# A preln decoder on one core: the second attention core turns its own queries and values, and the first projection starts with the loading

## The chip, the cores and the metric

The kernel runs on one core of one Trainium2 chip. Its time is the device time of one execution in microseconds, the median of three runs. TensorE (PE) multiplies, and its weight loads (PEld) overlap with it; VectorE (DVE), ScalarE (ACT) and GpSimd (POOL) work on elements; SyncE (SP) issues the transfers. All engines run their own instruction streams and meet through semaphores.

## The reference

Six blocks follow one another on x of 128 sequences x 64 tokens x 128 features (8192 tokens). Only the first two are touched by the change, and the third by what it needs cleared:

```python
x = x + _L0_attn_ref(_layernorm(x), Wq, Wk, Wv, Wo, rel_emb)     # 16 heads of 8, relative bias
x = x + _L0_xattn_ref(_layernorm(x), ctx_1024, ctx_1024)         # no weights at all
x = x + _L0_ffn_ref(_layernorm(x), ...)                          # 8 experts, top 2
x = x + _L1_attn_ref(...); x = x + _L1_xattn_ref(..., mask); x = x + _L1_ffn_ref(...)
```

`_layernorm(x)` is (x - mean) / sqrt(var + 1e-5) over the 128 features, without scale or shift. `_L0_xattn_ref` takes the normalized x itself as queries and the context itself as keys and values; its output is added to x without a projection.

## The kernel before

x stays in SBUF as 64 tiles of 128 tokens (`g.x`); a chunk is 4 tiles (`PER_CHUNK`), so there are 16 chunks. The work is a row of blocks. Each is a `with nc.Block()` with one function per engine, and at its end all engines meet in a barrier. The blocks that matter here, in order:

- `start_block` (L177): SyncE loads x in 8 pieces and the constants; VectorE measures each tile (`bn_stats`, L215), then `moments` makes mean and variance of all 64 tiles at once, ScalarE takes the root (L207), VectorE the reciprocal (L223).
- `project_block(..., by_place=True)` (L263): per chunk VectorE normalizes four tiles (L329), TensorE transposes them (L392), ScalarE keeps the result in `attn_kt` (L365), TensorE multiplies by Wq (L398), ScalarE copies the product twice: in an order scattered by place (`place_qi`, L368) and straight (`attn_qt`, L371). SyncE loads Wq and issues three transfers that clear the rows of the experts' scratch in DRAM (`rows_to_experts`, L304), each 2560 KB, from one zero row of 512 B in SBUF that is read again and again.
- `bias_block`: relative bias, keys and values of the first attention.
- `core_block("core0", wo=..., bias=True, ahead=True)`: the first attention's core. While it runs, SyncE loads the context over the keys that are used up (`attn_kt`), and two pieces of the context in an order for values (`g.turned`, L791).
- `norm_block("norm1")`: `moments`, root (L251), reciprocal (L246).
- `project_block("proj1")`: here VectorE normalizes two tiles of each chunk and ScalarE two (L348), TensorE transposes, ScalarE keeps them in `attn_qt` as queries (L362), VectorE transposes the context into the values `attn_v` in blocks (L336); GpSimd clears a tile of 128x5120 (L312), and SyncE clears the last wave's rows from it (L298) and waits for that before the block may end.
- `core_block("core1")`: the second attention's core.

In `core_block` every engine runs through the 64 tiles by steps. In step k TensorE subtracts the maximum of tile k (the shift, `p_s` with `spread`, L965), makes the scores of tile k+2 (`p_s` with `kst` and `qm`, L997), and the product with values of tile k-1 (`p_o`, L1015). VectorE takes the maximum of tile k+2 (L858, L871) and divides the output of tile k-1 (L880, L891); GpSimd spreads the maximum (L813) and, in the second core, adds the output to x (L827); ScalarE takes the exponential (L905) and lays out keys (L922) and queries (L932) for two tiles in turn. SyncE loads the values of a group of two tiles by four transfers (`vb`, L782). `sweep` writes the first and last steps out and puts the middle into a loop of 12 steps. `p_o` has one bank in the first core and two in the second (`outs`).

## Time and profile before

| | us |
|---|---|
| median of 3 runs | 1880.92 (1868.2 to 1881.33) |
| the profiled execution | 1871.88 |
| its span, first to last instruction | 1870.1 |
| TensorE busy in the span | 1504.5 (80%) |
| VectorE busy | 1076.0 (58%) |
| ScalarE busy | 1046.8 (56%) |
| GpSimd busy | 551.8 (30%) |

All times below count from the span's start. A row of the timeline is: start us, length us, engine, line, operation, output<-input, number of instructions merged into the row, and in brackets the idle time before it with what ended it. SPq is SyncE's queue of DMA issues, and its length is that of the issues, not of the transfers. A row by stage (windows) is: stretch, its length, busy us and instructions of PE, PEld, DVE, ACT and POOL, the granted TensorE clock as a share of full speed, the DMA engines' busy share, and GB/s.

### The profile page before, as it was taken

What the parts mean: (1) busy time and instruction counts of PE and PEld (TensorE: products, weight loads), DVE (VectorE), ACT (ScalarE), POOL (GpSimd) and SP (SyncE); (2) the same over time, 40 slices, a digit from 0 to 9 for tenths busy, and PEclk for the clock granted to TensorE, in tenths of its full rate; (3) what the DMA queues carried; (4) which work ended last, traced back from release to release, by engine and by line L of the source; (5) the groups of instructions that cost most, each with busy time, mean ns of one, the idle gap of its engine ahead of it and who ended that gap; (6) DMA issues with size and microseconds to landing.
All of it is one profiled execution on the core that took longest, in us unless ns stands there. A gap on an engine that the chain in (4) does not pass through costs nothing. (4 is left out here: it accounts for less than half of the span.)

```text
span 1870.1 us, 45556 instructions
## 1 busy us (share of the span) xinstructions
PE 1504.5 (80%) x16501; PEld 1166.6 (62%) x16502; DVE 1076.0 (58%) x2866; ACT 1046.8 (56%) x2089; POOL 551.8 (30%) x570
## 2 busy tenths in 40 slices
PE   4899599996799971413837397799999989999898
PEld 2688477775677750223827386566666568887576
DVE  6233288887677760301413165899875557676863
ACT  4433398995788740001615276567774566665485
POOL 0000033331355537572152402554111034343000
PEclk9999799997899975555959698899999999999899
DMA  7599978772211131111423243110000322121101
GB/s 253 139 243 239 242 193 226 194 207 71 94 31 26 28 141 63 35 52 37 113 59 106 65 112 98 32 29 18 1 1 3 86 62 62 58 59 42 46 23 68
DMA packets 181225, 170.96 MB, mean 91 GB/s; under 512 B 22128, under 2 KB 167024, under 8 KB 177904
## 3 DMA queue, kind: packets, MB, share of 16 engines
q1 hardware_dynamic: 172912, 152.56, 29.1%
q0 software_dynamic: 8192, 16.79, 3.0%
q8 instruction: 76, 1.25, 0.3%
q14 instruction: 45, 0.37, 0.1%
HBM read 88.02 MB, written 67.11 MB: 83 GB/s over the span
## 5 line engine op out<-in xcount | busy, mean ns | idle before, releaser
L813 POOL TENSOR_TENSOR core_spread<-core_top,g_delta 128x512 bf16<-128x512 bf16 x192 | 200.4, 1044 | 364.8 <-DVE core_top L871 310.6
L858 DVE TRANSPOSE_TENSOR_REDUCE core_top<-core_p_s 128x32 bf16<-128x1024 f32 x192 | 240.0, 1250 | 113.9 <-PE core_p_s L997 111.2
L905 ACT ACTIVATE core_prob<-core_p_s 128x1024 f32<-128x1024 f32 x192 | 196.7, 1024 | 104.7 <-PE core_p_s L965 100.3
L997 PEld LDWEIGHTS core_p_s<-core_qm,core_kst 64*128 64x128 f32 x3072 | 192.2, 192 | 85.3 <-issue 76.0
L997 PE MATMUL core_p_s<-core_qm,core_kst 64*128 64x128 f32 x3072 | 228.9, 290 | 15.9 <-ACT core_qm L932 12.8
L1015 PE MATMUL core_p_o<-core_vb,core_prob 128*64 128x36 f32 x6144 | 216.7, 227 | 9.6 <-DVE core_on L891 9.0
L1015 PEld LDWEIGHTS core_p_o<-core_vb,core_prob 128*64 128x64 f32 x6144 | 195.4, 138 | 35.7 <-issue 12.3
L922 ACT ACTIVATE core_kst<-attn_kt,g_const 128x256 f32 (+1 forms) x384 | 162.9, 498 | 15.7 <-PEq L589 12.1
L1058 POOL DMA_INDIRECT experts_yg<-rows_of_experts,experts_index x128 | 123.9, 968 | 155.3 <-DMA rows_of_experts<-experts_yb 117.4
L1237 POOL DMA_INDIRECT rows_to_experts<-moe_xn,experts_index x128 | 123.6, 965 | 77.0 <-issue 38.4
L1394 ACT ACTIVATE moe_act_t<-moe_p_h,moe_held 128x128 f32<-128x128 f32 x320 | 100.3, 365 | 67.7 <-DMA g_x<-in_x 34.3
L1306 PE MATMUL moe_p_h<-moe_xtb,moe_held 128*128 128x128 f32 x640 | 105.2, 289 | 38.8 <-issue 36.9
L1313 PE MATMUL moe_p_y<-experts_w,moe_act_t 128*128 x640 | 108.1, 294 | 33.3 <-ACT moe_act_t L1394 22.1
L1525 DVE TENSOR_TENSOR experts_yb<-moe_p_y,moe_b3w 128x128 f32<-128x128 f32 x160 | 46.7, 292 | 141.7 <-PE moe_p_y L1313 61.7
L631 PEld LDWEIGHTS bias_p_b<-place_qi,bias_rel 128*64 128x64 f32 x2048 | 113.1, 138 | 16.9 <-issue 6.8
L1675 PE MATMUL mem_p_h<-mem_ctx_t,experts_w1g 128*128 128x512 f32 x256 | 121.2, 606 | 1.5 <-ACT mem_ctx_t L1734 1.3
L965 PE MATMUL core_p_s<-core_spread,g_neg 128*128 128x512 bf16 x384 | 116.6, 386 | 6.2 <-POOL core_spread L813 6.1
L631 PE MATMUL bias_p_b<-place_qi,bias_rel 128*64 128x128 f32 x2048 | 117.2, 276 | 3.9 <-DMA bias_rel<-in_rel 3.9
L1306 PEld LDWEIGHTS moe_p_h<-moe_xtb,moe_held 128*128 128x128 f32 x640 | 89.0, 201 | 42.5 <-issue 38.8
L1388 ACT COPY moe_xtb<-moe_p_x 128x128 f32<-128x128 f32 x160 | 42.6, 266 | 124.3 <-PE moe_p_x L1297 83.2
L1313 PEld LDWEIGHTS moe_p_y<-experts_w,moe_act_t 128*128 128x128 f32 x640 | 87.8, 199 | 35.8 <-issue 35.5
L674 DVE COPY bias_keep<-bias_p_b 128x512 f32<-128x512 f32 x64 | 43.0, 690 | 104.0 <-PE bias_p_b L631 65.4
(278 smaller groups left out, 2750.7 us busy)
## 6 DMA issues: line engine op xcount, KB each, us to landing
bias_scratch<-bias_keep SPq DMA_DIRECT2D x64, 512.0 KB, 6.8
core_bt<-bias_scratch SPq DMA_DIRECT2D x64, 512.0 KB, 5.1
core_vb<-attn_v SPq DMA_DIRECT2D x384, 36.0 KB, 1.9
moe_xb<-rows_to_experts SPq DMA_DIRECT2D x80, 128.0 KB
rows_of_experts<-experts_yb SPq DMA_DIRECT2D x80, 128.0 KB, 1.8
depths_mask<-in_mask SPq DMA_DIRECT2D x64, 128.0 KB
rows_to_experts<-g_zero SPq DMA_DIRECT2D x3, 2560.0 KB, 19.4
g_x<-in_x SPq DMA_DIRECT2D x8, 512.0 KB, 7.3
```

The lines of the kernel that those rows point to most:

```text
L631: last = nc.tensor.matmul(p_b[64 * e:64 * e + 64, q % 4, r, :], rel[:, h % 2, e, SEQ - 1 - i:REL - i], g.qi[:, i, :], start=True, stop=True)
L813: nc.gpsimd.tensor_tensor(spread[:, par, :, :], bc(top2[:, par, :].rearrange("p (n o) -> p n o", o=1), PARTS, 16, 32), bc(g.delta[:].rearr ...
L858: v.tensor_reduce(top[:, par, :], p_s[:, slot, :, :].rearrange("p g (n c) -> p (g n) c", c=32), AX.X, ALU.max, apply_transpose=True).then_ ...
L905: nc.scalar.activation(prob[:, par, :, :, :, :, :].rearrange("p g b h r i -> p (g b h r i)"), p_s[:, ph % SLOTS, :, :].rearrange("p g c -> ...
L922: nc.scalar.activation(kst[:, ((ph + 4) // 2) % 2, :, :, 32 * hh:32 * hh + 32], g.kt[:, bass.ds(n * 2 * SEQ, 4 * SEQ)].rearrange("p (b h j ...
L997: last = mm(p_s[:, slot, half, at:at + 2 * SEQ], kst[rows, gs, 2 * sub + b, jh, :], qm[rows, gs, 2 * sub + b, :], start=not mask and at == ...
L1015: last = mm(p_o[64 * b:64 * b + 64, (ph - 1) % outs, 4 * VCOL * r:4 * VCOL * (r + 1)], prob[:, par, r // 2, b, jh, r % 2, :], vb[:, gs, :, ...
L1058: nc.gpsimd.indirect_dma_start(g.yg[:, w % 2, t, j, :], None, g.ys_dram[w], bass.IndirectOffsetOnAxis(ap=g.index[:, w, j, t:t + 1], axis=0 ...
L1237: nc.gpsimd.indirect_dma_start(g.xs_dram[w], bass.IndirectOffsetOnAxis(ap=index[:, w, j, t:t + 1], axis=0), xn[:, w, t, :], None).then_inc ...
L1306: mm(p_h[:, u % 2, hb * D:(hb + 1) * D], held[:, u % 4, hb * D:(hb + 1) * D], xtb[:, u % 2, :], start=True, stop=True).then_inc(s_h, 1)
L1313: last = mm(p_y[:, u % 2, 0:D], act_t[:, u % 2, hb, :], w3[:, bass.ds(e, 1), hb, :].rearrange("p o d -> p (o d)"), start=(hb == 0), stop=( ...
L1675: last = mm(p_h[:, e, :], w1g[:, f, e * D:(e + 1) * D], ctx_t[:, f, :], start=f == 0, stop=f == 3)
```

## The change

Three things are changed.

1. `start_block` and the first `project_block` are one block. The statistics are finished in five parts of 8, 8, 16, 16 and 16 tiles, each with its own moments, root and reciprocal. GpSimd normalizes (`tensor_scalar` with mean and reciprocal), instead of VectorE. ScalarE keeps the transposed source and the straight copy of the queries; the scattered copy is made by VectorE from the straight one. GpSimd also makes `g.zero` and the ones in `g.v2`.
2. `norm_block("norm1")` and `project_block("proj1")` are gone. `core_block` has a flag `project`, set for the second core: it begins with moments, root and reciprocal, and then each chunk is normalized by GpSimd (10 steps ahead), transposed by TensorE (7 ahead), kept by ScalarE (5 ahead), and the values are transposed by VectorE (6 ahead) from `g.turned`, now three pieces of one chunk each, which SyncE loads as it goes. `p_o` has one bank there, as the other one is needed for the transposes. VectorE's and GpSimd's steps are all written out.
3. All four clearing transfers of `rows_to_experts` are issued by ScalarE at the head of the second core, from the zero row; the 128x5120 tile and its clearing go.

```diff
-AHEAD = 2 + 8
+AHEAD = 3 + 8
@@ start_block: GpSimd, VectorE (ScalarE and TensorE as described) @@
+    parts = ((0, 8), (8, 16), (16, 32), (32, 48), (48, 64))
+            @block.gpsimd
+            def _(pool):
+                nc.gpsimd.memset(g.zero[:], 0.0).then_inc(s_set, 1)
+                for p, (first, end) in enumerate(parts):
+                    pool.wait_ge(s_rstd, p + 1)
+                    for n in range(first // PER_CHUNK, end // PER_CHUNK):
+                        need(pool, s_tr, n - 2)
+                        for u in range(PER_CHUNK):
+                            t = n * PER_CHUNK + u
+                            nc.gpsimd.tensor_scalar(
+                                xn[:, n % 3, u * D:(u + 1) * D], g.x[:, t, :], g.mean[:, t:t + 1],
+                                g.rstd[:, t:t + 1], ALU.subtract, ALU.mult).then_inc(s_xn, 1)
+                nc.gpsimd.memset(g.v2[:, :, :, :, DH], 1.0).then_inc(s_set, 1)
...
+                def by_place(first, end):
+                    for n in range(first, end):
+                        dve.wait_ge(s_qt, n + 1)
+                        v.tensor_copy(
+                            g.qi[:, :, n * CSEQ:(n + 1) * CSEQ].rearrange("p i b -> p b i"),
+                            g.qt[:, n * CTOK:(n + 1) * CTOK].rearrange("p (b i) -> p b i", i=SEQ)
+                            ).then_inc(s_qi, 1)
+                stats(0)
+                variance(0)
+                stats(1)
+                inverse(0)
+                variance(1)
+                stats(2)
+                inverse(1)
+                variance(2)
+                by_place(0, 1)
+                inverse(2)
+                by_place(1, 2)
+                stats(3)
+                by_place(2, 3)
+                variance(3)
+                by_place(3, 6)
+                inverse(3)
+                stats(4)
+                variance(4)
+                by_place(6, 10)
+                inverse(4)
+                by_place(10, CHUNKS)
...
+                def source(n):
+                    if n < CHUNKS:
+                        act.wait_ge(s_tr, n + 1)
+                        nc.scalar.copy(g.kt[:, n * CTOK:(n + 1) * CTOK], p_t[:, n % 2, :]).then_inc(s_src, 1)
+
+                def queries(first, end):
+                    for n in range(first, end):
+                        source(n + 1)
+                        act.wait_ge(s_proj, n + 1)
+                        nc.scalar.copy(g.qt[:, n * CTOK:(n + 1) * CTOK], p_q[:, n % 2, :]).then_inc(s_qt, 1)
@@ core_block @@
-        outs = 1 if wo else 2
+        outs = 1 if wo or project else 2
...
+                    if project and par == 0 and inside(n, GROUPS) and inside(n + 6, GROUPS):
+                        need(sp, s_turned, n + 2)
+                        sp.dma_start(g.turned[:, ph // 2, :], turned_rows(io, n * (CTOK // 2) + 3 * CTOK)
+                                     ).then_inc(s_ctx[ph // 2], 16)
...
+                        if project:
+                            need(sp, s_turned, n - par + 2)
...
-                    if k in (1, 9):
-                        sp.dma_start(g.turned[:, k // 8, :], turned_rows(io, k // 8)
+                    if k in (1, 5, 9):
+                        sp.dma_start(g.turned[:, k // 4, :], turned_rows(io, k // 4 * CTOK)
...
+                def normed(c, place):
+                    need(pool, s_tr, c - 8)
+                    for u in range(PER_CHUNK):
+                        nc.gpsimd.tensor_scalar(
+                            xn[:, place, u * D:(u + 1) * D],
+                            g.x[:, bass.ds(c + u, 1), :].rearrange("p o d -> p (o d)"),
+                            g.mean[:, bass.ds(c + u, 1)], g.rstd[:, bass.ds(c + u, 1)],
+                            ALU.subtract, ALU.mult).then_inc(s_xn, 1)
...
+                    c = k + 10
+                    if project and ph % 4 == 2 and inside(c, TILES):
+                        normed(c, (ph + 10) // 4 % 3)
+                if project:
+                    for k in range(-10, TILES + 2):
+                        step(k, k % PERIOD)
...
+                if project:
+                    moments(v, dve, g, half, sq, var, s_v, s_var)
+                    dve.wait_ge(s_root, 1)
+                    v.reciprocal(g.rstd[:], half[:]).then_inc(s_rstd, 1)
+                    dve.wait_ge(g.s_ahead, 16 * AHEAD)
...
+                    c = k + 6
+                    if project and ph % 4 == 2 and inside(c, TILES):
+                        place = (ph + 6) // 4 % 3
+                        need(dve, s_ctx[place], 16 * (r + (base + 6) // PERIOD))
+                        v.transpose(
+                            g.v2[:, bass.ds(c * 2, CSEQ), :, :, 0:DH].rearrange("p b h r d -> p (b h) d r"),
+                            g.turned[:, place, :]).then_inc(s_turned, 2)
...
+                if project:
+                    for rows in g.xs_dram:
+                        nc.scalar.dma_start(
+                            rows.rearrange("(p r) d -> p r d", p=PARTS),
+                            bc(g.zero[:].rearrange("p (o d) -> p o d", o=1), PARTS, BLOCKS, D)
+                            ).then_inc(g.s_cleared, 16)
+                    act.wait_ge(s_var, 1)
+                    nc.scalar.activation(half[:], var[:], ACT.Sqrt).then_inc(s_root, 1)
+                    act.wait_ge(g.s_ahead, 16 * AHEAD)
...
+                    c = k + 5
+                    if project and ph % 4 == 3 and inside(c, TILES):
+                        need(act, s_tr, c + 4)
+                        nc.scalar.copy(g.qt[:, bass.ds(c * D, CTOK)], p_t[:]).then_inc(s_src, 4)
...
+                    c = k + 7
+                    if project and ph % 4 == 1 and inside(c, TILES):
+                        place = (ph + 7) // 4 % 3
+                        need(pe, s_xn, c + 4)
+                        need(pe, s_src, c)
+                        for u in range(PER_CHUNK):
+                            last = nc.tensor.transpose(p_t[:, u * D:(u + 1) * D],
+                                                       xn[:, place, u * D:(u + 1) * D],
+                                                       g.const[:, C_ID:C_ID + 128])
+                        last.then_inc(s_tr, 4)
@@ program @@
-        start_block(nc, g, io)
-                project_block(nc, g, io, "proj0", "a0_wq", by_place=True)
+                start_block(nc, g, io, "a0_wq")
                 bias_block(nc, g, io)
-                g.turned = Mem(nc, context, "context").sb("turned", [PARTS, 2, 4 * CTOK])
+                g.turned = Mem(nc, context, "context").sb("turned", [PARTS, 3, CTOK])
                 core_block(nc, g, io, "core0", wo="a0_wo", bias=True, ahead=True)
-                norm_block(nc, g, "norm1")
-                project_block(nc, g, io, "proj1")
-            core_block(nc, g, io, "core1")
+                core_block(nc, g, io, "core1", project=True)
```

## Rows read from the trace of the kernel before

**Rows 1.** By stage: one stretch of the first projection, and the second core's loop.
```profile
25.00:30.00 5.00, 4.83 (x17) 2.59 (x16) 3.45 (x14) 3.42 (x7) 0.00 (x0) 1.00 0.99 290
490.00:652.00 162.00, 161.99 (x3008) 126.06 (x3006) 118.88 (x301) 131.17 (x236) 87.55 (x120) 1.00 0.11 28
```

**Rows 2.** Timeline of the front: first statistics, reciprocal, and copies of the projection.
```profile
4.52 1.64 DVE L215 BATCH_NORM_STATS2 g_stat<-g_x 128x6 f32<-128x128 f32 x8 [4.37 <-DMA g_x<-in_x]
...
19.68 0.55 DVE L223 RECIPROCAL g_rstd<-start_half 128x64 f32<-128x64 f32 x1
...
40.09 1.23 ACT L368 COPY place_qi<-proj_p_q 128x512 f32 x1
...
55.38 0.66 ACT L371 COPY attn_qt<-proj_p_q 128x512 f32<-128x512 f32 x1
```

**Rows 3.** The three clearing issues of SyncE, by line: ns min/median/max, and landing.
```profile
L304 SPq DMA_DIRECT2D rows_to_experts<-g_zero x3: 645/7344/9084, 21.0 to 29.1; - x3
...
DMA to landing us min/median/max: 10.9/19.4/21.0
```

**Rows 4.** Timeline of the gap between the two cores.
```profile
445.18 1.28 ACT L251 ACT_TABLE_LOAD   x1 [4.12 <-PEq L743]
...
446.60 0.26 ACT L251 ACTIVATE norm_half<-norm_var 128x64 f32<-128x64 f32 x1
446.89 0.55 DVE L246 RECIPROCAL g_rstd<-norm_half 128x64 f32<-128x64 f32 x1 [0.32 <-ACT norm_half L251]
447.72 4.37 POOL L312 MEMSET proj_zeros<- 128x5120 f32 x1 [14.20 <-POOLq L234]
...
447.90 4.83 DVE L329 TENSOR_SCALAR proj_xn<-g_x,g_mean,g_rstd 128x128 f32<-128x128 f32 x4
...
452.29 1.97 PE L392 MATMUL proj_p_t<-g_const,proj_xn 128*128 128x128 f32 x8 [9.09 <-DVE proj_xn L329]
453.44 0.59 ACT L362 COPY attn_qt<-proj_p_t 128x512 f32<-128x512 f32 x1 [3.77 <-PE proj_p_t L392]
...
465.35 0.51 SPq L298 DMA_DIRECT2D rows_to_experts<-proj_zeros  x1
...
473.12 2.92 DVE L336 STREAM_TRANSPOSE attn_v<-context_turned 128x512 f32<-128x512 f32 x3
...
478.27 1.70 ACT L922 ACTIVATE core_kst<-attn_kt,g_const 128x256 f32<-128x256 f32 x4 [3.26 <-PEq L288]
...
480.87 3.79 PE L997 MATMUL core_p_s<-core_qm,core_kst 64*128 64x128 f32 x32 [6.48 <-ACT core_qm L932]
```

**Rows 5.** Timeline of one period of the second core's loop.
```profile
560.00 0.60 PE L965 MATMUL core_p_s<-core_spread,g_neg 128*128 128x512 bf16 x2
...
561.63 1.13 PE L1015 MATMUL core_p_o<-core_vb,core_prob 128*64 128x36 f32 x32
...
561.75 1.25 DVE L858 TRANSPOSE_TENSOR_REDUCE core_top<-core_p_s 128x32 bf16<-128x1024 f32 x1 [0.69 <-PE core_p_s L997]
562.69 0.60 PE L965 MATMUL core_p_s<-core_spread,g_neg 128*128 128x512 bf16 x2
...
563.34 1.04 POOL L813 TENSOR_TENSOR core_spread<-core_top,g_delta 128x512 bf16<-128x512 bf16 x1 [1.23 <-DVE core_top L871]
563.46 0.29 DVE L891 TENSOR_TENSOR core_on<-core_p_o,core_rsum 128x128 f32<-128x128 f32 x1
```

**Rows 6.** Timeline of the first core's loop: four transposes and what follows.
```profile
300.87 0.66 PE L1026 MATMUL core_p_y<-g_const,core_on 128*128 128x128 f32 x4
...
301.37 0.59 PE L965 MATMUL core_p_s<-core_spread,g_neg 128*128 128x512 bf16 x2
```

**Rows 7.** Groups by line: count, busy us, mean ns, idle before, releasers.
```profile
L674 DVE COPY bias_keep<-bias_p_b 128x512 f32<-128x512 f32 x64 | 43.0, 690 | 104.0 <-PE bias_p_b L631 65.4 <-DMA bias_scratch<-bias_keep 38.6
...
L827 POOL TENSOR_TENSOR g_x<-g_x,core_on 128x128 f32 x48 | 22.0, 458 | 0.0
```

**Rows 8.** Timeline of SyncE's queue in the second core: one value load.
```profile
559.52 0.53 SPq L782 DMA_DIRECT2D core_vb<-attn_v  x1
```

More of the change, by code:

```diff
@@ L211, in _, with stats @@
                 v = nc.vector
-                for q in range(pieces):
-                    dve.wait_ge(s_x[q], 16)
-                    for t in range(q * per, (q + 1) * per):
+                def stats(p):
+                    for t in range(*parts[p]):
+                        if t % per == 0:
+                            dve.wait_ge(s_x[t // per], 16)
                         v.bn_stats(g.stat[:, t, :], g.x[:, t, :]).then_inc(s_stat, 1)
-                dve.wait_ge(s_stat, TILES)
-                moments(v, dve, g, half, sq, var, s_v, s_var)
@@ new lines, in inverse @@
+                def inverse(p):
+                    part = slice(*parts[p])
+                    dve.wait_ge(s_root, p + 1)
+                    v.reciprocal(g.rstd[:, part], half[:, part]).then_inc(s_rstd, 1)
+                def by_place(first, end):
[5 more added lines that the diff above has]
+                            ).then_inc(s_qi, 1)
@@ new lines, in _, with root @@
+                by_place(6, 10)
+                inverse(4)
+                by_place(10, CHUNKS)
+                dve.wait_ge(s_const, 16)
+                v.tensor_copy(g.neg[:], g.const[:, C_NEG:C_NEG + 128]).then_inc(s_set, 1)
+                v.tensor_copy(g.delta[:], g.const[:, C_DELTA:C_DELTA + 32]).then_inc(s_set, 1)
+            @block.scalar
+            def _(act):
+                def root(p):
+                    part = slice(*parts[p])
+                    act.wait_ge(s_var, p + 1)
+                    nc.scalar.activation(half[:, part], var[:, part], ACT.Sqrt).then_inc(s_root, 1)
+                def source(n):
[7 more added lines that the diff above has]
+                        nc.scalar.copy(g.qt[:, n * CTOK:(n + 1) * CTOK], p_q[:, n % 2, :]).then_inc(s_qt, 1)
+                root(0)
+                root(1)
+                source(0)
+                queries(0, 2)
+                root(2)
+                queries(2, 6)
+                root(3)
+                queries(6, 10)
+                root(4)
+                queries(10, CHUNKS)
@@ new lines, in _, with turn @@
+            @block.tensor
+            def _(pe):
+                pe.wait_ge(s_const, 16)
+                def turn(n):
+                    if n < CHUNKS:
+                        pe.wait_ge(s_xn, PER_CHUNK * (n + 1))
+                        need(pe, s_src, n - 1)
+                        for u in range(PER_CHUNK):
+                            last = nc.tensor.transpose(p_t[:, n % 2, u * D:(u + 1) * D],
+                                                       xn[:, n % 3, u * D:(u + 1) * D],
+                                                       g.const[:, C_ID:C_ID + 128])
+                        last.then_inc(s_tr, 1)
+                turn(0)
+                pe.wait_ge(s_w, 16)
+                for n in range(CHUNKS):
+                    turn(n + 1)
+                    pe.wait_ge(s_src, n + 1)
+                    need(pe, s_qt, n - 1)
+                    nc.tensor.matmul(p_q[:, n % 2, :], w[:], g.kt[:, n * CTOK:(n + 1) * CTOK],
+                                     start=True, stop=True).then_inc(s_proj, 1)
@@ L403 @@
+    return rows[:, :, bass.ds(first, CTOK)]
 class Ahead:
@@ L682, in _, with core_block @@
                     pair(h)
-def core_block(nc, g, io, tag, wo=None, bo=None, bias=False, mask=None, ahead=False):
+def core_block(nc, g, io, tag, wo=None, bo=None, bias=False, mask=None, ahead=False, project=False):
     with ExitStack() as stack:
@@ L723, in core_block @@
             bow = m.sb("bo", [PARTS, D])
+        if project:
+            half, sq, var = (m.sb(n, [PARTS, TILES]) for n in ("half", "sq", "var"))
+            xn = m.sb("xn", [PARTS, 3, CTOK])
+            p_t = m.ps("p_t", [PARTS, CTOK])
+            s_v, s_var, s_root, s_rstd = (m.sem(n) for n in (
+                "vector_step", "variance", "root", "rstd_ready"))
+            s_xn, s_tr, s_src, s_turned = (m.sem(n) for n in (
+                "xn_ready", "transposed", "source_kept", "values_turned"))
+            s_ctx = [m.sem(f"context_in{n}") for n in range(3)]
         if bias:
```

187 lines of the change are left out of this document (38 added, 149 removed).

## Prediction

> **What bounds the kernel now.** I read the time table by stage first, then the timeline of each stretch that the change touches, then one period of the second core's loop, and last the rows by engine for the prices of single operations. The profiled execution took 1871.88 us, of which 1870.1 are the span; the 1.8 us around it are launch and don't change. The median of the three timed runs is 1880.92, which is 9.0 us above the profiled one, and the three lie 13 us apart. So my sum of gains and losses is made in the profiled execution and then laid on the median. A difference of under 1% (18.8 us) can't be told from none here.
>
> Four stretches matter, and the edit touches nothing else. The front of the kernel (loading, statistics, first projection) goes from 0 to 56.0 us: the statistics end with the reciprocal at 19.68 + 0.55 = 20.2, and the last copy of the projection at 55.38 + 0.66 = 56.0 [rows 2]. The reader should see that the projection waits for all of the statistics, though the first pieces of x are there at 4.52. Then the first core, which is left as it is apart from three smaller context loads. Then the gap between the cores, from 445.2 to the first scores of the second core at 480.87: statistics until 447.4, 28 us of projection, and a block end that is set by the clearing of the last rows (issued at 465.35) and the last value transposes (473.12 + 2.92 = 476.0) [rows 4]. Last the second core's loop: from 490 to 652 TensorE is busy 161.99 of 162.00 us at full clock [rows 1], one tile every 562.69 - 560.00 = 2.69 us [rows 5]. It is TensorE-bound there, so all that TensorE gets there costs its full price, and what the other engines get is free while it fits.
>
> **The front block.** The new block normalizes on GpSimd as soon as a part of the statistics is there, and the ScalarE copy in scattered order (1.23 us) becomes a VectorE copy behind the loop. VectorE: 8 tiles of statistics take 1.64 us, so part 0 is measured at 4.5 + 1.6 = 6.2 [rows 2]. From the start of the moments to the root is 1.4 us (445.2 to 446.60), and the reciprocal is short [rows 4]. With part 1's statistics between, the first reciprocal lands at 6.2 + 1.4 + 1.6 + 0.3 = 9.5. From there GpSimd does 64 subtractions with multiplication on 128x128. No such operation of GpSimd is in the trace. Its nearest row is the 128x128 addition with two inputs, 0.458 us; from below, the clearing of 5120 columns in 4.37 us gives 0.85 ns a column, so 0.11 us for 128 [rows 4, 7]. I take 0.40, close to the addition, since it has one input less and the fixed part stays: 16 chunks of 1.6 us are 25.6. At three part boundaries VectorE's order makes GpSimd wait, by my walk through it 1.8, 1.5 and 1.5 us: the last chunk is normalized at 9.5 + 25.6 + 4.8 = 39.9. The tail behind it is transposes to copy 1.15 (452.29 to 453.44), two copies of 0.6, the scattered copy 0.9 (between VectorE's 0.69 for a like size and ScalarE's 1.23), and about 1.0 for product and hand-overs, 4.3 in all [rows 2, 4, 7]. VectorE alone has 13.1 + 5 x 1.7 + 16 x 0.9 = 36 us of work from 4.5 on, so it isn't behind. ScalarE has two copies a chunk instead of three. End at 44.2 against 56.0: -11.8. With 0.458 it is 3.7 us later, with 0.29 VectorE ends it at about 42: between -8 and -14. I take -11, for a boundary that goes worse than in my walk.
>
> GpSimd is here also beside VectorE's SBUF-to-SBUF copies. The trace shows what that can do: in the gap four VectorE normalizations took 4.83 us, because they sat behind a GpSimd clearing of 4.37 us [rows 4]. The Trainium skill, SBUF - State Buffer, on DVE and GpSimd, says that the two share a port pair which one instruction holds exclusively if VectorE's is a copy or tensor_scalar in a two-port mode. The trace agrees in this one place. If each of the 16 scattered copies (0.69) kept GpSimd waiting, 11 us would be added, less what falls into the 4.8 us of gaps: about +7, and the front would give only -4. That is a rival below.
>
> The front loses its three clearing transfers (SyncE, behind nothing there): nobody waited for them, worth 0.
>
> **The gap between the cores.** The two blocks with their barriers go, but the root that everything waits for now sits on ScalarE's queue behind four issues of clearing transfers (2560 KB each, one row of 512 B at a time). This is where I choose. SyncE issued three of the same kind: 0.65, 7.34 and 9.08 us [rows 3]. Only the first was cheap; then the issuing engine stood until the transfers had made room, at 290 GB/s [rows 1], which is 9.0 us for 2.62 MB. Four of them on ScalarE are 0.65 + 7.34 + 9.08 + 9.08 = 26.2 us, from 445.3 to 471.5. No transfer is issued by ScalarE in this trace, so the price is bounded by four times 0.65 = 2.6 from below and 26.2 from above; I take 26.2, as the transfer is the same to the byte.
>
> Then in order: table load and root 1.28 + 0.26 (to 473.0), reciprocal 0.84 from root's start as in 446.60 to 447.44 (473.6), four GpSimd normalizations 1.6 (475.3), transposes to copy 1.15 (476.4), copy 0.59 (477.0), keys, queries and hand-over to the first scores 2.6 as in 478.27 to 480.87 [rows 4]. The first scores start at 479.7 instead of 480.87: -1. All 35 us of the old gap are taken from one cover and given to another. TensorE is at its lower level (half the clock) in the old gap and at the first scores, and idles before them in the new one, so the slow first microseconds stay.
>
> The Trainium skill, DMA: Bandwidth & Descriptors, "Issuing engines are not separate DMA queues", says that initiating takes sequencer time "which is usually small relative to the DMA itself". By that the issues would be nothing; the SyncE rows say otherwise, and I go by them. The rule's result is a rival.
>
> The transfers end at 445.3 + 10.5 MB / 290 GB/s + 1 = 483, beside the first value loads, which are needed only three tiles after the first scores. Cost 0, up to 3.
>
> **The loop.** TensorE gets four transposes a chunk: in the first core from the same four to the next instruction is 301.37 - 300.87 = 0.50 us [rows 6]. Two of 16 chunks come before the first scores: 14 x 0.50 = +7.0. GpSimd: the spread starts at 563.34, lasts 1.04, and 1.19 us of the period are idle; it ends 1.0 us before the shift that uses it. A burst of 1.6 fits into 1.19 idle + 0.45 of longer period, with 1.0 spare. VectorE: a value transpose is 2.92 / 3 = 0.97 [rows 4]. Its place is after the output at 563.46 + 0.29, ahead of the maximum that starts 0.69 later [rows 5]; as TensorE's four transposes come just before, the maximum is due 0.5 later anyway: 0.97 against 1.19, free. The output bank is now single: the product with values must wait for the output of the tile before (done at 563.75, next product 561.63 + 2.69 = 564.32), 0.57 to spare. ScalarE's copy (0.59) falls into the step with the shorter query work. SyncE gets one context load a chunk beside eight value loads of 0.53 each [rows 8], in 11.2 us; its new wait for the values stands ahead of value loads which have them six tiles early. So the loop is +7, from +6 to +12 if the single bank costs 0.3 us a chunk. Loops of VectorE and GpSimd are written out; priced at nothing, up to +2 for fetching.
>
> **Sum.** -11 - 1 + 7 = -5: profiled 1867, and on the median 1880.9 - 5 = 1876.
>
> **Rivals.** (a) ScalarE isn't held by its issues. All of the gap's chain starts 26.2 - 2.6 = 23.6 us sooner, first scores at 456: -29, and perhaps +4 back, as the value loads of the first ten tiles run beside the clearing. 1852 to 1856. For it: no row shows ScalarE held by an issue. Against: same transfer, same DMA engines. (The skill's sentence on issuing engines, above, would give this.) (b) The shared port in the front block as above: -4 - 1 + 7 = +2, 1883. For it: 4.83 beside 4.37. Against: the scattered copy isn't the operation that this row shows held, and GpSimd's single instructions are short. (c) Slower: GpSimd's normalization costs 0.8 us, not 0.4. It decides from 0.60 on, where 9.5 + 64 x 0.60 + 4.3 + gaps reaches the old 56. At 0.8 the front ends at 65 to 66 (+9), the gap is 1.6 later (+1), and in the loop the burst of 3.2 exceeds 1.64 + 1.0 by 0.6, times 14 is +8 on top of the +7: +25, 1906. For it: two per-partition operands, which no GpSimd row has. Against: one tensor input only.
>
> **Chances.** Forecast 0.47, (a) 0.22, (b) 0.18, (c) 0.13. Faster by over 1% is (a), 0.22; slower is (c) with little else, 0.12; the rest is within 1%, 0.66. Range: the forecast with the scatter of the runs is 1864 to 1888; (b) and the loop's upper bound take it to 1892, and (a) reaches down to 1848; only (c) stays out.
>
> **What would show it.** In the new trace: four issues on ScalarE's queue from 445 minus the front's gain, the later ones of 7 to 9 us each; the root right behind them; first scores 35 us after the first core's end; the bias block's start near 44; GpSimd rows of 0.4 us; a loop of 11.25 us per four tiles with TensorE without gaps. I am wrong if ScalarE's issues are short, if GpSimd's rows are over 0.6, or if TensorE waits for the output of the tile before.

## The result and the profile after

| | before | changed |
|---|---|---|
| median (10 runs each, side by side) | 1873.75 (1868.2 to 1881.33) | 1898.68 (1894.2 to 1901.77) |
| ratio to before, 95% interval | | 1.0128 [1.0107, 1.0148] |
| profiled span | 1870.1 | 1893.5 |
| first bias product (the front is over) | 58.42 | 69.15 |
| first core's end (next block's first instruction on ScalarE) | 445.18 | 455.19 |
| first scores of the second core | 480.87 | 491.22 |
| second core's end (table load of the next statistics) | 657.77 | 683.37 |

The changed kernel is 1.3% slower, outside the forecast's range. The four marks divide the 23.4 us of span: front +10.73, bias and first core -0.7 (386.76 before, 386.04 after), gap +0.34 (35.69 to 36.03), second core +15.25 (176.90 to 192.15), everything behind it -2.2 (1212.33 to 1210.13). The last stretch was not touched. Over all kernels of this study it lies between 1207.8 (e3) and 1221.7 (e6), so a single span is trusted to some 7 us here, and the marks are read instead. The medians differ by 24.9.

**The front.** GpSimd's row by line, and its timeline, then TensorE's and VectorE's at the front's end (they answer to [rows 2]):

```profile
L215 POOL TENSOR_SCALAR start_xn<-g_x,g_mean,g_rstd 128x128 f32<-128x128 f32 x64 | 54.0, 855 | 7.8 <-DVE g_rstd L237 7.8
```
```profile
8.76 53.98 POOL L215 TENSOR_SCALAR start_xn<-g_x,g_mean,g_rstd 128x128 f32<-128x128 f32 x64 [7.80 <-DVE g_rstd L237]
62.69 1.94 POOL L218 MEMSET attn_v<- 128x1024 f32 x1
```
```profile
62.80 0.66 PE L308 MATMUL start_p_t<-g_const,start_xn 128*128 128x128 f32 x4 [1.86 <-POOL start_xn L215]
63.29 1.96 PE L318 MATMUL start_p_q<-attn_kt,start_w 128*128 128x512 f32 x4
69.15 3.26 PE L586 MATMUL bias_p_b<-place_qi,bias_rel 128*64 128x128 f32 x36 [3.90 <-DMA bias_rel<-in_rel]
```
```profile
65.91 0.60 DVE L242 COPY place_qi<-attn_qt 128x512 f32<-128x512 f32 x1 [0.34 <-ACT attn_qt L287]
```

The 64 normalizations are one unbroken row of GpSimd from 8.76 to 62.7: 0.855 us each, and none of the waits for statistics that I had walked through. TensorE, ScalarE and VectorE all wait behind it. The tail is near the forecast of 4.3: from GpSimd's last to the last scattered copy's end (66.5) 3.8 us.

**The gap.** Timelines of ScalarE and of TensorE (they answer to [rows 4], and the issues to [rows 3]):

```profile
455.19 26.30 ACTq L908 DMA_DIRECT2D rows_to_experts<-g_zero  x4
481.52 1.28 ACT L913 ACT_TABLE_LOAD   x1 [30.44 <-issue]
482.81 0.26 ACT L913 ACTIVATE core_half<-core_var 128x64 f32<-128x64 f32 x1
488.18 0.59 ACT L964 COPY attn_qt<-core_p_t 128x512 f32<-128x512 f32 x1 [5.11 <-PE core_p_t L1066]
488.66 1.70 ACT L938 ACTIVATE core_kst<-attn_kt,g_const 128x256 f32<-128x256 f32 x4
```
```profile
486.95 1.12 PE L1066 MATMUL core_p_t<-g_const,core_xn 128*128 128x128 f32 x4 [33.74 <-POOL core_xn L783]
```

ScalarE stood in its own DMA issues for 26.30 us. The reader should note where this stands: in the row of the queue (ACTq) and as "issue" in the bracket of the next instruction; the count of busy time of ScalarE has none of it.

**The second core's loop.** TensorE and GpSimd over four tiles (they answer to [rows 5]; the four transposes to [rows 6]):

```profile
560.16 0.66 PE L1066 MATMUL core_p_t<-g_const,core_xn 128*128 128x128 f32 x4
560.65 0.59 PE L988 MATMUL core_p_s<-core_spread,g_neg 128*128 128x512 bf16 x2
...
563.33 0.61 PE L988 MATMUL core_p_s<-core_spread,g_neg 128*128 128x512 bf16 x2
...
566.46 0.60 PE L988 MATMUL core_p_s<-core_spread,g_neg 128*128 128x512 bf16 x2 [0.37 <-POOL core_spread L796]
...
569.14 0.60 PE L988 MATMUL core_p_s<-core_spread,g_neg 128*128 128x512 bf16 x2
...
572.32 0.59 PE L988 MATMUL core_p_s<-core_spread,g_neg 128*128 128x512 bf16 x2
```
```profile
562.25 3.14 POOL L783 TENSOR_SCALAR core_xn<-g_x,g_mean,g_rstd 128x128 f32<-128x128 f32 x4
565.35 1.05 POOL L796 TENSOR_TENSOR core_spread<-core_top,g_delta 128x512 bf16<-128x512 bf16 x1
```

Four tiles take 572.32 - 560.65 = 11.67 us instead of 10.75: 0.49 for the transposes and 0.43 because the burst of 3.14 makes the next spread late. The transposes come 14 times behind the first scores, and the wait for a late spread is in the trace 13 times (from 508 to 648). That is 6.9 + 5.6 = 12.5 of the 15.25.

The rest lies at the two ends of the core. At its end TensorE waits three times for VectorE's output of the tile before, 1.60 us in all; the kernel before, with two banks for the output, has no such wait:

```profile
676.68 1.13 PE L1038 MATMUL core_p_o<-core_vb,core_prob 128*64 128x36 f32 x32 [0.60 <-DVE core_on L893]
678.57 1.13 PE L1038 MATMUL core_p_o<-core_vb,core_prob 128*64 128x36 f32 x32 [0.23 <-DVE core_on L893]
680.47 1.13 PE L1038 MATMUL core_p_o<-core_vb,core_prob 128*64 128x36 f32 x32 [0.77 <-DVE core_on L893]
```

At its start TensorE fell back to half its clock for some 3 us in this execution. Here is that stretch of the changed kernel, and the stretch at the same distance from the first scores in e4 (below), whose second core is the same code:

```profile
496.50:500.00 3.50, 3.50 (x25) 2.41 (x26) 1.44 (x2) 3.16 (x6) 0.81 (x1) 0.54 0.04 11
```
```profile
486.08:489.58 3.50, 3.50 (x61) 2.80 (x60) 2.06 (x3) 3.36 (x6) 1.59 (x2) 1.00 0.00 0
```
TensorE was busy in both, with a granted clock of 0.54 against 1.00, and got 25 instructions done against 61. Just before, it had stood 1.73 us waiting for a spread (1.25 in e4). From the first scores to the core's end the changed kernel took 192.15, but e3, e4 and e6, with the same loop, took 190.3 each. So 1.8 of the 15.25 belong to this execution and not to the change. Most of it is there by the fifth shift, which comes 508.13 - 491.22 = 16.91 us behind the first scores, and 15.33 in e4: 1.6 later. What let the clock fall here and not there isn't shown. With 12.5 for the loop and 1.6 for the end, the terms add up to 15.7, 0.4 more than measured.

### The profile page after: what moved, and what is told of

Its sections match the earlier page's. It is cut to its first block and busy times, and to the rows that moved or that the text cites. A ratio compares the mean times of both kernels' runs of the same rounds, so it can differ in the third digit from the quotient of the medians.

```text
span 1893.5 us, 45249 instructions
## 1 busy us (share of the span) xinstructions
PE 1501.6 (79%) x16501; PEld 1164.2 (61%) x16502; DVE 1059.2 (56%) x2815; ACT 1022.6 (54%) x2045; POOL 651.9 (34%) x699
## 3 DMA queue, kind: packets, MB, share of 16 engines
q10 hardware_dynamic: 20544, 10.49, 1.9%
## 5 line engine op out<-in xcount | busy, mean ns | idle before, releaser
L1038 PE MATMUL core_p_o<-core_vb,core_prob 128*64 128x36 f32 x6144 | 216.7, 227 | 11.1 <-DVE core_on L893 10.6
L988 PE MATMUL core_p_s<-core_spread,g_neg 128*128 128x512 bf16 x384 | 116.5, 385 | 10.9 <-POOL core_spread L796 10.9
## 6 DMA issues: line engine op xcount, KB each, us to landing
rows_to_experts<-g_zero ACTq DMA_DIRECT2D x4, 2560.0 KB, 20.1
```

The costliest lines, as they stand in the source:

```text
L1038: last = mm(p_o[64 * b:64 * b + 64, (ph - 1) % outs, 4 * VCOL * r:4 * VCOL * (r + 1)], prob[:, par, r // 2, b, jh, r % 2, :], vb[:, gs, :, ...
```

## The experiments

Every kernel is the changed one with the edit named. "Front" is the time of the first bias product, "core" the stretch from the first core's end to the second's, both read from one execution. The core of changed, e5, e10 and e11 holds a longer stretch at half clock near its first steps, as shown above; for changed it is worth 1.8 us.

| kernel | front | core | span | median | ratio to before, interval |
|---|---|---|---|---|---|
| before | 58.42 | 212.59 | 1870.1 | 1873.75 | |
| changed | 69.15 | 228.18 | 1893.5 | 1898.68 | 1.0128 [1.0107, 1.0148] |
| e1 clearing on SyncE | 69.91 | 201.26 | 1868.7 | 1870.31 | 1.0009 [0.9988, 1.003] |
| e2 one normalization a step | 69.59 | 221.17 | 1888.6 | 1887.94 | 1.01 [1.0062, 1.0138] |
| e3 front shared with ScalarE | 61.77 | 226.34 | 1880.7 | 1885.33 | 1.0098 [1.0064, 1.0131] |
| e4 front of before | 58.28 | 226.36 | 1884.0 | 1886.46 | 1.0097 [1.0066, 1.0128] |
| e5 clearing from a wide tile | 71.55 | 217.05 | 1885.2 | 1886.96, one run | |
| e6 root first | 69.33 | 224.22 | 1900.3 | 1902.11, one run | |
| e7 forms | 59.36 | 220.34 | 1879.2 | 1881.01, one run | |
| e9 three mends | 50.85 | 195.98 | 1846.1 | 1851.77 | 0.9871 [0.9848, 0.9895] |
| e10 more forms | 54.92 | 221.40 | 1878.5 | 1880.28, one run | |
| e11 ones first | 50.64 | 197.33 | 1849.5 | 1855.91 | 0.9891 [0.9869, 0.9912] |

**e1: the clearing off ScalarE.**
```diff
@@ start_block, SyncE, behind the loads @@
+                sp.wait_ge(s_made, 1)
+                for rows in g.xs_dram:
+                    sp.dma_start(
...
@@ core_block, ScalarE @@
-                    for rows in g.xs_dram:
-                        nc.scalar.dma_start(
...
```


> The changed kernel, but SyncE issues the four clearing transfers in the front block, behind the loads of x, instead of ScalarE at the head of the second core. Theory (ScalarE's queue is held by its issues, and the root waits behind them): the stretch from the first core's end to the first scores falls from 36.0 to about 10 us (2.4 to the reciprocal, 3.1 for four GpSimd normalizations, 1.2 transposes, 0.6 copy, 2.6 keys and queries), front and loop stay: 26 us less than the changed kernel, about 1873. Rival 1 (the stretch is set by something else, the transfers' traffic or the value loads): under 5 us. Rival 2 (the transfers then delay the front, whose SyncE queue they hold up to 50 us): the front, 66 us long now, grows by up to 5.

The core took 201.26 instead of 228.18, 26.9 less. The gap gives 25.2 of it: the first scores come 464.62 - 453.82 = 10.80 behind the first core's end instead of 36.03. The other 1.7 come from changed's own stretch at half clock. The front's mark is 0.8 later, which is less than the 2.4 between changed and e5, whose fronts are the same code. ScalarE's timeline there, TensorE's, and SyncE's in the front:

```profile
453.82 1.28 ACT L915 ACT_TABLE_LOAD   x1 [3.19 <-PEq L714]
456.23 0.26 ACT L915 ACTIVATE core_half<-core_var 128x64 f32<-128x64 f32 x1 [1.12 <-DVE core_var L174]
461.58 0.59 ACT L966 COPY attn_qt<-core_p_t 128x512 f32<-128x512 f32 x1 [5.10 <-PE core_p_t L1068]
```
```profile
464.62 3.78 PE L1022 MATMUL core_p_s<-core_qm,core_kst 64*128 64x128 f32 x32
```
```profile
5.75 31.91 SPq L208 DMA_DIRECT2D rows_to_experts<-g_zero  x4
```
So the whole second-core part of the change is worth -11.3 against before (212.59) once its root isn't held, and the hold alone cost 25.2. SyncE is held even longer (31.9), with nobody behind it.

**e2: one normalization in each step instead of four in one.**
```diff
-                    if project and ph % 4 == 2 and inside(c, TILES):
-                        normed(c, (ph + 10) // 4 % 3)
+                    if project and inside(k + 11, TILES):
+                        normed(k + 11)
```


> The changed kernel, but in the second core's loop GpSimd normalizes one tile in each step instead of four in every fourth. Theory (a burst of 3.1 us makes one spread in four late, 0.37 us of TensorE waiting a chunk): four tiles take 11.25 to 11.3 us instead of 11.67, 5 to 6 us less in all, about 1893. Rival (TensorE's wait comes from the single output bank, or from the value transposes on VectorE): four tiles stay at 11.67, no change. Rival 2 (GpSimd with 2.30 us of work a step of 2.8 is late in every step): slower.

The core took 7.0 less than in changed, and 5.2 less than in e3 and e4, which is near what the late spreads cost (13 x 0.43 = 5.6). GpSimd's timeline has room again, and TensorE's four tiles take 573.26 - 562.03 = 11.23 us, the transposes and nothing else:

```profile
562.68 1.04 POOL L796 TENSOR_TENSOR core_spread<-core_top,g_delta 128x512 bf16<-128x512 bf16 x1 [0.45 <-DVE core_top L872]
563.68 0.45 POOL L810 TENSOR_TENSOR g_x<-g_x,core_on 128x128 f32<-128x128 f32 x1
564.12 0.79 POOL L784 TENSOR_SCALAR core_xn<-g_x,g_mean,g_rstd 128x128 f32<-128x128 f32 x1
```
GpSimd does the same 64 instructions at the same price. It is the burst that cost 0.43 a chunk, not GpSimd's total.

**e3: two of a chunk's four tiles normalized by ScalarE in the front.**
```diff
@@ GpSimd @@
+                            if u >= 2:
+                                continue
@@ ScalarE, behind the copy of the queries of chunk n @@
+                    rest(n + 2)
```


> The changed kernel, but in the front block ScalarE normalizes two tiles of each chunk and GpSimd two (and VectorE takes the statistics of parts 3 to 4 a little earlier). Theory (the front is bound by 64 GpSimd operations of 0.84 us): GpSimd's part falls by half to 27 us, ScalarE's rises to 31 us, the first bias product comes at 46 to 50 us instead of 69.2, total about 1877. Rival (GpSimd's operations are long because VectorE's copies and statistics hold a shared port): they grow further as the stretch gets denser, to over 0.95 us each, and the front stays above 55.

7.4 us earlier than changed, but far from what I expected. Timelines of one period, TensorE, ScalarE, GpSimd:

```profile
43.51 0.63 PE L326 MATMUL start_p_t<-g_const,start_xn 128*128 128x128 f32 x4 [1.50 <-POOL start_xn L219]
43.97 1.02 PE L336 MATMUL start_p_q<-attn_kt,start_w 128*128 128x512 f32 x2
```
```profile
42.53 0.88 ACT L296 ACTIVATE start_xn<-g_x,start_lean,g_rstd 128x128 f32<-128x128 f32 x2
44.17 0.59 ACT L287 COPY attn_kt<-start_p_t 128x512 f32<-128x512 f32 x1 [0.76 <-PE start_p_t L326]
45.03 0.58 ACT L307 COPY attn_qt<-start_p_q 128x512 f32<-128x512 f32 x1 [0.27 <-PE start_p_q L336]
45.51 0.88 ACT L296 ACTIVATE start_xn<-g_x,start_lean,g_rstd 128x128 f32<-128x128 f32 x2
```
```profile
41.25 1.57 POOL L219 TENSOR_SCALAR start_xn<-g_x,g_mean,g_rstd 128x128 f32<-128x128 f32 x2 [1.35 <-PE start_p_t L326]
```
The bracket of the transposes names GpSimd, but GpSimd was done at 41.25 + 1.57 = 42.82 and ScalarE's two normalizations end at 43.4, 0.1 before the transposes start. The period of 2.98 is a circle through two queues in order: ScalarE's normalization, transposes, the product behind them, the copy of the product, the next normalization. No engine is full. GpSimd's price stayed (0.830), so it is my order of ScalarE's queue that failed here, and not a contention.

**e4: the two front blocks of before without their clearing, the rest as changed.**


> The second core of the changed kernel, with the front of the kernel before (separate loading and projection, VectorE normalizes), without any clearing there. Theory: the parts add up, so it is 10.7 us less than the changed kernel, about 1888, and first bias product at 58. Rival (the changed front also changes what follows, for instance by code or transfers that are fetched): another sum than 10.7.

58.28, that is 10.9 less: by the marks the front's part is additive. Its core of 226.36 is 13.8 over before's 212.59, and with the front's 10.7 this makes 24.5, against 24.9 in the medians. The times alone would not show it: the intervals of e4 and of changed overlap, as do those of e2 and e3 with changed.

**e5: does the hold count bytes or pieces?** The same four transfers from ScalarE, read from a 128x5120 tile of zeros instead of one 512 B row.


> As changed, but ScalarE issues its four clearing transfers from a 128x5120 tile of zeros (made there by GpSimd in about 4.4 us) instead of from one row of 512 B read again and again; bytes and place are the same. Theory one (the issuing engine is held for the number of pieces that a transfer falls into): the four issues take about 0.5 us each, the root starts at about 455 + 5 + 2 = 462 instead of 482.8, the first scores at about 471 instead of 491.2, the run is 20 us shorter. Theory two (held for the bytes that must move first): the first is short, the others take 7 to 9 us, and the scores come at 494 or later.

```profile
460.95 3.54 ACTq L912 DMA_DIRECT2D rows_to_experts<-core_zeros  x4
```
```profile
474.22 3.05 PE L1024 MATMUL core_p_s<-core_qm,core_kst 64*128 64x128 f32 x32
...
489.86 1.93 PE L1042 MATMUL core_p_o<-core_vb,core_prob 128*64 128x36 f32 x32 [5.98 <-DMA core_vb<-attn_v]
```
Same bytes, same queue, 3.54 instead of 26.30: it isn't the bytes that hold the issuer. The transfers themselves were hardly shorter (median from issue to landing 17.7 us against 20.1). The trace's DMA table has 576 packets for these 10.49 MB; in changed, from the narrow row, the same 10.49 MB are 20,544. The edit changes two things at once, the size of the pieces and that one row is read again and again, and no run parts them; the number of pieces is the simpler reading. But the root ran at 465.8 (4.4 of it for making the tile), the scores came 17 us sooner (18.4 counted from the first core's end), and then SyncE's value loads landed late behind the clearing: TensorE waited 5.98 for values, and its granted clock was 0.50 from 487 to 493. Behind the first scores the core took 7.2 longer than in changed. Measured from the first core's end (456.56, the start of the tile's making) to the second's (673.61) the core took 217.05: 11.1 less, not 17 or more. Theory one was right on the issue and wrong on the total, as it left out what the unheld transfers run into. This is one run.

**e6: the root ahead of the issues.** Two lines of ScalarE's head change places.


> As changed, but the root stands ahead of ScalarE's four clearing issues. The issues still take 26 us, and the first copy of transposed queries and the key layout wait for them. Theory one (what counts is ScalarE's queue, whatever stands in it): GpSimd's normalization of the first chunk runs at 458 to 463 behind the issues' cover, the first copy moves from 488.2 to about 484, the first scores from 491.2 to about 487.5: 4 us shorter, not 26. Rival (only the root's wait counts): the scores come 25 us sooner.

```profile
456.82 28.33 ACTq L910 DMA_DIRECT2D rows_to_experts<-g_zero  x4
485.27 0.58 ACT L964 COPY attn_qt<-core_p_t 128x512 f32<-128x512 f32 x1 [28.20 <-issue]
```
```profile
486.00 1.08 PE L1066 MATMUL core_p_t<-g_const,core_xn 128*128 128x128 f32 x4 [23.95 <-ACT attn_qt L964]
488.30 3.55 PE L1020 MATMUL core_p_s<-core_qm,core_kst 64*128 64x128 f32 x32 [1.22 <-ACT core_qm L950]
```
The gap is 33.9 instead of 36.0, 2.1 shorter where about 4 was expected, since the issues took 2.0 longer here. The core is 4.0 shorter (224.22), the other 1.8 being changed's stretch at half clock. The last stretch, which the edit doesn't touch, is 11.5 longer, so that the one time says nothing. As theory one has it: what waits is everything in ScalarE's queue. That the root is first helps only until the first copy.

**e7 and e10: what makes GpSimd's instruction dear?** In e7 the front subtracts 0.0 and multiplies by 1.0, and the second core subtracts the mean alone. In e10 the front has one multiplication by 1.0, and the second core subtracts the mean as a two-input operation with the mean repeated. Each leaves out the part of the normalization that is named.


> As changed, but the front's 64 GpSimd instructions subtract 0.0 and multiply by 1.0 (constants in the instruction; so the front's normalization is left out), and the second core's 64 only subtract the mean (one operand per partition, one operation; the scaling is left out). Theory one (the operands per partition make the price): 0.40 to 0.46 us each in the front, whose first bias product then comes at about 46 to 48 instead of 69.2 (what the prediction forecast), and something between 0.4 and 0.8 in the second core. Rival (any GpSimd instruction of this kind on 128x128 costs 0.8): both stay at 0.80 to 0.86, and the front at 69.

> As changed, but the front's 64 GpSimd instructions are one multiplication by the constant 1.0 (the normalization there is left out), and the second core's 64 subtract the mean as a two-input operation whose second input is the mean repeated over 128 columns (the scaling is left out). Theory one (the price lies in the number of operations and of operands per partition): the single operation without operands per partition takes about 0.50 in the front against 0.698 with two operations, first bias product at about 50; the two-input form takes 0.46, as GpSimd's addition does. Rival (the one-input form has its own high base): the front stays at 0.60 or more and comes at 55 to 58.

GpSimd's rows by line, of e7 and then of e10:

```profile
L215 POOL TENSOR_SCALAR start_xn<-g_x 128x128 f32<-128x128 f32 x64 | 42.9, 698 | 9.1 <-DVE g_rstd L237 9.0
L783 POOL TENSOR_SCALAR core_xn<-g_x,g_mean 128x128 f32<-128x128 f32 x64 | 37.4, 604 | 26.6 <-DVE g_rstd L830 26.6
```
```profile
L215 POOL TENSOR_SCALAR start_xn<-g_x 128x128 f32<-128x128 f32 x64 | 35.5, 582 | 12.0 <-DVE g_rstd L237 11.9
L810 POOL TENSOR_TENSOR g_x<-g_x,core_on 128x128 f32<-128x128 f32 x64 | 29.1, 455 | 3.8 <-DVE core_on L893 3.8
L783 POOL TENSOR_TENSOR core_xn<-g_x,g_mean 128x128 f32<-128x128 f32 x64 | 23.4, 397 | 26.5 <-DVE g_rstd L830 26.5
```
Neither theory holds alone. The one-input form has a base of its own near 0.6 even with one operation and no operand per partition (0.582), above the two-input form (0.397 and 0.455); the second operation adds 0.12 (0.582 to 0.698), the two operands per partition 0.16 (0.698 to 0.855). The front follows the price: 69.15 at 0.855, 59.36 at 0.698, 54.92 at 0.582. From the first two, 9.8 us for 64 x 0.157 = 10.0. From 0.698 to 0.582 it is 4.4 for 64 x 0.116 = 7.4, because GpSimd's waits for statistics grow from 9.0 to 11.9: a cheaper instruction runs into them. Before's 58.42 is reached at 0.68, not at the 0.60 of my rival. In e7's loop the burst of 2.34 fits: four tiles take 11.23. All of this is from one execution each, and whether 0.0 and 1.0 cost what other constants would wasn't tried.

**e9: three mends together**, clearing on SyncE as in e1, single steps as in e2, and in the front two of four tiles normalized by VectorE, with four places for normalized chunks.
```diff
@@ VectorE's order, a part of it; rest normalizes tiles 2 and 3 of its chunks @@
+                rest(2, 4)
+                by_place(0, 1)
+                inverse(2)
+                stats(3)
+                by_place(1, 2)
+                rest(4, 6)
```


> The changed kernel with three mends: the four clearing issues on SyncE in the front, GpSimd's normalization in the second core one tile a step, and in the front two of four tiles of a chunk normalized by VectorE in a ring of four places. Front: VectorE then has 0.8 of statistics, 0.35 of moments, 0.6 of scattered copy and 0.68 of normalization a chunk, 2.4 us, against GpSimd's 1.7; 16 chunks from 4.5 on end at 43, and 4 to 5 of tail: first bias product at about 50 to 52 instead of 69.2. Then -26 for the clearing and -8 for the loop, as measured one by one. Sum 1899 - 18 - 26 - 8 = about 1847, a ratio of about 0.986 to the kernel before. Rival (VectorE and GpSimd keep each other waiting in the front): their instructions grow, first bias product at 58 or later, 1855.

1851.77, ratio 0.9871 [0.9848, 0.9895]: faster than both kernels. Front 50.85 (forecast 50 to 52), core 195.98, which is 32.2 less than changed: 25.2 for the gap as in e1, 5.2 for the burst as in e2, and 1.8 for the stretch at half clock. GpSimd's and VectorE's rows by line in the front, and VectorE's of the kernel before:

```profile
L225 POOL TENSOR_SCALAR start_xn<-g_x,g_mean,g_rstd 128x128 f32<-128x128 f32 x32 | 29.2, 925 | 11.1 <-DVE g_rstd L247 11.1
L264 DVE TENSOR_SCALAR start_xn<-g_x,g_mean,g_rstd 128x128 f32<-128x128 f32 x32 | 11.4, 435 | 0.0
```
```profile
L329 DVE TENSOR_SCALAR proj_xn<-g_x,g_mean,g_rstd 128x128 f32<-128x128 f32 x64 | 17.5, 341 | 9.1 <-PE proj_p_t L392 9.1
```
The same operation costs GpSimd more than twice what it costs VectorE, and side by side both grew: 0.855 to 0.925, and 0.341 to 0.435. The rival was right that they disturb each other, and wrong in the size: 32 x 0.07 + 32 x 0.09 = 5 us, spread over two engines.

**e11: GpSimd's 1.9 us of ones moved from behind its last normalization to its start**, since in e9 this row of VectorE stood beside it:

```profile
41.15 2.95 DVE L252 COPY place_qi<-attn_qt 128x512 f32<-128x512 f32 x2
```


> The combined kernel (clearing on SyncE, normalization by single steps, VectorE and GpSimd sharing the front), with one more move: GpSimd writes the ones beside the values (1.9 us) at its start, where it waits for the first statistics, instead of behind its last normalization, where two of VectorE's scattered copies took 2.95 us beside it instead of 1.2. Theory: first bias product at 49.2 instead of 50.9, 1.7 us shorter, which the timing can hardly tell. Rival (ScalarE's copies of the last chunks set the end, not VectorE): no earlier than 50.5. Ratio to the kernel before again 0.985 to 0.989.

The scattered copies end at 45.1 instead of 47.0, so the theory holds up to there. The first bias product came at 50.64 all the same, because its load, issued 1.9 earlier, met the last clearing transfers (the DMA engines moved 269 GB/s from 45 to 50):

```profile
50.64 5.71 PE L619 MATMUL bias_p_b<-place_qi,bias_rel 128*64 128x128 f32 x64 [6.78 <-DMA bias_rel<-in_rel]
```
TensorE waited 6.78 for it instead of 5.13 in e9 and 3.90 in changed. The clearing in the front, priced at nothing, looks like the next bound; no run tried the front of e11 without it. 0.9891 against 0.9871 can't be told apart; e11's longer core (197.33 against 195.98) is TensorE at half clock for 8 us behind the first scores, against some 3.6 us in e9.

## Why the prediction was wrong, step by step

- **What bounds each stretch: right.** TensorE's loop took every added microsecond in full, and nothing outside the four stretches moved beyond its scatter. The base was off too: the median of three, 1880.92, became 1873.75 with ten runs, but 1898.68 lies outside the range all the same.
- **GpSimd's normalization: the step that failed.** "I take 0.40, close to the addition, since it has one input less and the fixed part stays" gave 25.6 us for 64; they took 54.0 (0.855 each) in the front and 0.798 each in the core. The bounds 0.11 and 0.458 were rows of other operations: a clearing and a two-input addition. Both lie below the whole family: e7 and e10 put the one-input form at 0.58 bare. "One input less" lowered my value, when the form with two operations and two operands per partition is the dearer one. The upper end should have been left open: an upper bound taken from another form is none.
- **The front: mechanism right, size off.** The walk (start 9.5, tail 4.3, 64 x price) with 0.855 in place of 0.40 gives 9.5 + 54.7 + 4.3 = 68.5 for the last copy; it was 66.5. The waits at part boundaries vanished, as a slow GpSimd is never ahead of the statistics. They come back when it is fast: in e10, at 0.582, they are 2.14, 0.77 and 1.02. No run has the front at 0.40, so that the -11 would have come with that price isn't shown. The scattered copy was priced at 0.9 and took 0.62 (x16), with no effect. Forecast -11, measured +10.7.
- **The clearing on ScalarE: right in size and place, not in what holds.** 26.2 forecast from SyncE's three issues, 26.30 measured, with the first issue short (0.61) and the last 9.09; e1 takes it away and gets 25.2 in the gap. The rival "not held" is refuted. The prediction had the hold as 9.0 us for 2.62 MB at 290 GB/s, that is by bytes; by e5 the same bytes in large pieces hold ScalarE for 3.54. The Trainium skill, DMA: Bandwidth & Descriptors, "Issuing engines are not separate DMA queues", has initiating as usually small beside the transfer itself: by e5 (3.54) that fits transfers of large pieces, by the 26.30 it doesn't fit those of 512 B.
- **The gap: -1 forecast, +0.3 measured.** The difference is four normalizations at 0.8 instead of 0.4 (+1.6).
- **The loop: +7 forecast, +15.25 measured.** The transposes cost 0.49 against 0.50. The single output bank shows no wait in the steady loop, where the prediction found 0.57 to spare. At the core's end, where only products follow one another, it costs 1.6 (0.60 + 0.23 + 0.77), and the prediction had it at nothing there: one of its own signs of being wrong. The value transpose was hidden (1.09, and the maximum behind it waits for TensorE all the same). "A burst of 1.6 fits" became 3.14, which is late by 0.43; at 2.34 it fits, as the 2.64 of room said. 13 late spreads make 5.6. The changed profile's second stretch at half clock adds some 1.6 to 1.8, where the prediction had the slow first microseconds unchanged. In e2, with neither, the loop is 8.3 over before: 6.9 of transposes (14 x 0.49) and the 1.6 of the bank make 8.5.
- **The rivals.** (c) had the mechanism, the place and the sum: front +9, gap +1, core +15, in all +25; measured +10.7, +0.3, +15.25, in all +24.9 in the medians. That its core fits so well is in part luck: it had the late spreads at +8, where they took 5.6, and had neither the bank's 1.6 nor the clock's 1.8. It got 0.13, which was too little for a price without a row of its own. (b), the shared port, wasn't seen on the scattered copies of the changed front (0.62 each while GpSimd ran without a break). By GpSimd's 0.855 there against 0.798 in the core it can have cost some 64 x 0.057 = 3.6 us, and whether that is its cause wasn't tried apart. It shows plainly only beside GpSimd's long clearings:

```profile
455.90 1.36 DVE L170 TENSOR_SCALAR g_mean<-g_mean 128x64 f32<-128x64 f32 x1
```
This VectorE instruction took 0.20 in the front of before; here GpSimd's clearing of `core_vb` stood beside it (455.19 to 457.21), and it ended just behind it. The Trainium skill, SBUF — State Buffer, "Who interferes with whom", has the shared port pair held by one instruction to its end if VectorE's is one of those, as `copy` and `tensor_scalar`, that can run in a two-port mode. This row agrees, as do the 2.95 of e9 and e11, which is without it.

## What to carry to other kernels

Before moving an operation to another engine, find a row of that very form there: two-input, one-input, number of operations, operands per partition. If there is none, leave the upper end open and put real weight on it, because the same guess enters every stretch at once. A row of transfers in many small pieces holds the queue that issues them (26.3 us for four of 2560 KB in 512 B pieces, the first issue alone being short), so give it to a queue with nothing behind it, and look what shares the DMA engines then. Work that is put on an engine with little slack per step goes one piece a step, not in a burst. Before a stretch of two single profiles is compared, look at the granted clock of its first microseconds.

## What was not expected of the hardware

- GpSimd, 128x128 of 32 bits: 0.855 and 0.798 us for (x - mean) x rstd, 0.698 with constants, 0.604 and 0.582 with one operation, but 0.397 to 0.458 for a two-input operation, even one whose second input is a repeated column. The Trainium skill, GPSIMD Engine Reference, "Engine selection", has two-input work on GpSimd as about twice as slow as on VectorE and one-input work as roughly line-rate. These rows differ: for the one-input (x - mean) x rstd it is 0.855 against VectorE's 0.341, and on GpSimd itself the one-input form is the dearer.
- The hold of an issuing engine goes by pieces rather than by bytes: 3.54 us for 576 packets, 26.30 for the same bytes in 512 B pieces (20,544 packets).
- TensorE's bracket in e3 named GpSimd where ScalarE, the later of two awaited, had just ended: ends must be compared by their times.
